# Graph network kernel: the first scaling of a dense chunk on VectorE instead of ScalarE in the message stage

### Which function is being tuned?

```python
edge_index = jnp.stack([src, dst])
x = _layernorm(x + _L0_gnn_ref(x, src, dst, ...), axis=-1)   # attention layer
x = _layernorm(x + _L1_gnn_ref(x, edge_index, edge_weight, ...), axis=-1)

# _L1_gnn_ref
em = jnp.concatenate([x[src], x[dst]], axis=-1)
em = relu(layer_norm(em @ msg_w + msg_b, msg_g, msg_beta)) * edge_weights[:, None]
msgs = segment_sum(em, dst, num_segments=num_nodes)
messages = msgs / (counts + 1e-08) * valid
gate = sigmoid(x @ gate_w + gate_b)
h_new = relu(layer_norm(jnp.concatenate([x, messages], axis=-1) @ upd_w + upd_b, upd_g, upd_beta))
return gate * h_new + (1.0 - gate) * x
```

### Which lines change?

In the message stage the scaling of the chunk's 8 tiles by ScalarE (8 instructions of 128x128) is replaced by one VectorE multiplication of 128x1024, whose second operand is the 8 factors of each partition, each broadcast over 128 columns. It stands on VectorE after the statistics of the second norm and before the shift of the edge messages. TensorE waits on VectorE's semaphore for it.

```diff
+            def dve_scale(self, dve, step, n):
+
+                x_of, k, lag, items = self.sets[n]
+                dve.wait_ge(self.s_rstd, self.count(step))
+                xb, p = x_of(step.back(lag)), self.parts
+                r = self.r[0:p, step.ring(2), self.at[n]:self.at[n] + k].rearrange("p (k a) -> p k a", a=1)
+                nc.vector.tensor_tensor(xb, xb, r.to_broadcast([p, k, F]), ALU.mult).then_inc(self.s_done_v[n], 1)
...
                     if chunk.back(2).on(CHUNKS):
                         dense.dve_mix(dve, chunk.back(2))
                         norm2.dve_stats(dve, chunk.back(2))
+                    if chunk.on(CHUNKS):
+                        norm1.dve_scale(dve, chunk, 0)
                     if old.on(EG):
                         msg.shift(nc.vector, old)
...
                     if new.on(EG):
                         msg.act_copy_group(act, new, 0)
-                    if chunk.on(CHUNKS):
-                        norm1.act_scale(act, chunk, 0, range(T))
                     if new.on(EG):
                         msg.act_copy_group(act, new, 1)
...
                     if chunk.on(CHUNKS):
-                        pe.wait_ge(norm1.s_done_a[0], chunk.n + 1)
+                        pe.wait_ge(norm1.s_done_v[0], chunk.n + 1 - PART_A)
                         dense.pe_transpose(pe, chunk)
```

### What did one profiled run look like?

One profiled execution on the slowest core, in us unless ns is written; L12 is line 12 of the kernel. 1 busy time (PEld: TensorE's weight loads), 2 busy tenths in 40 slices (PEclk: granted clock), 3 DMA queues, 4 the chain that ended last, 5 costly groups with the idle time before them and its releaser, 6 DMA issues. The chain is left out here.

```text
span 2610.8 us, 38460 instructions
## 1 busy us (share of the span) xinstructions
PE 1497.4 (57%) x7126; PEld 1203.8 (46%) x7126; DVE 2097.6 (80%) x5882; ACT 1725.3 (66%) x7133; POOL 1543.3 (59%) x1313
## 2 busy tenths in 40 slices
PE   0388888888888710000026665656666666477775
PEld 0367666676677610000014444444444444366664
DVE  5477777777777779999937888889888888798986
ACT  0377777777777600188847777777777777577775
POOL 0477777767676735000048766676676673188887
PEclk9856556656565655555556766667676677677776
DMA  8434444444443300055565666556555553343342
GB/s 169 130 114 128 129 128 127 130 127 128 127 128 116 102 7 0 28 166 170 169 167 130 155 151 155 140 148 156 142 151 150 153 140 90 106 111 105 107 109 55
DMA packets 188766, 322.60 MB, mean 124 GB/s; under 512 B 77962, under 2 KB 85608, under 8 KB 188080
## 3 DMA queue, kind: packets, MB, share of 16 engines
q1 hardware_dynamic: 101380, 231.98, 28.4%
q0 software_dynamic: 87200, 88.94, 16.9%
HBM read 167.73 MB, written 128.18 MB: 113 GB/s over the span
## 5 line engine op out<-in xcount | busy, mean ns | idle before, releaser
L837 POOL DMA_INDIRECT arena<-in_x,idx x400 | 568.6, 1421 | 153.4 <-issue 106.6
L631 PE MATMUL bank<-w_ut,arena 128*128 128x129 f32 (+1 forms) x1968 | 447.9, 364 | 0.0
L601 PE MATMUL bank<-ident,arena 128*128 128x128 f32 (+1 forms) x1184 | 238.7, 347 | 325.6 <-ACT arena L507 269.2
L470 DVE BATCH_NORM_STATS2 norm_st<-arena 128x6 f32<-128x256 f32 (+1 forms) x1084 | 387.2, 417 | 33.6 <-DMA arena<-in_x 24.3
L540 ACT ACTIVATE arena<-arena,norm_nb,norm_r 128x128 f32<-128x128 f32 (+1 forms) x990 | 401.0, 481 | 15.3 <-DVE norm_nb L514 15.3
L617 ACT ACTIVATE arena<-bank 128x512 f32<-128x512 f32 (+1 forms) x296 | 169.7, 590 | 324.2 <-PE bank L601 305.3
L631 PEld LDWEIGHTS bank<-w_ut,arena 128*128 128x128 f32 (+1 forms) x1968 | 344.9, 248 | 77.8 <-issue 63.7
L601 PEld LDWEIGHTS bank<-ident,arena 128*128 128x128 f32 (+1 forms) x1184 | 180.1, 182 | 344.6 <-ACT arena L507 270.4
L1291 POOL DMA_INDIRECT edge_feat<-x_rows,idx x200 | 283.9, 1419 | 61.0 <-issue 59.8
L1518 POOL DMA_INDIRECT out_rows<-arena,idx x200 | 270.6, 1353 | 78.2 <-issue 71.5
L1291 POOL DMA_INDIRECT edge_feat<-g_rows,idx x200 | 252.5, 1263 | 92.9 <-POOL idx L1285 47.5
(11 more groups left out here) (239 smaller groups left out, 4037.3 us busy)
## 6 DMA issues: line engine op xcount, KB each, us to landing
out_rows<-arena SPq DMA_DIRECT2D x98, 512.0 KB
arena<-c_rows SPq DMA_DIRECT2D x50, 512.0 KB, 4.5
arena<-in_x POOLq DMA_DIRECT2D x50, 512.0 KB
arena<-in_x SPq DMA_DIRECT2D x48, 512.0 KB
xs_rows<-arena SPq DMA_DIRECT2D x50, 224.0 KB
xd_rows<-arena SPq DMA_DIRECT2D x50, 224.0 KB
arena<-xd_rows SPq DMA_DIRECT2D x50, 224.0 KB
g_rows<-arena SPq DMA_DIRECT2D x50, 224.0 KB
```

The costliest lines, as they stand in the source:

```text
L470: ins = V.bn_stats(pair.rearrange("p k s -> p (k s)"), x_of(step.back(lag))[:, t:t + 2, :].rearrange("p k f -> p f k"))
L601: ins = nc.tensor.transpose(bank[self.t_banks[g]][:, t * p:(t + 1) * p], rows[:, t, :], ident[0:p, 0:p])
L631: ins = nc.tensor.matmul(self.h(it, t, self.width), self.xt[par][:, t * p:(t + 1) * p], self.wx[:, 0:self.width], start=False, stop=last a ...
L837: nc.gpsimd.indirect_dma_start(out=rows2[:, p2, k * F:(k + 1) * F], out_offset=None, in_=x, in_offset=bass.IndirectOffsetOnAxis(ap=idx2[:, ...
```

### How fast was the old version?

| what | value |
|---|---|
| median of 3 runs | 2613.96 us (2604.6 to 2619.52) |
| the profiled execution: its own time / its span | 2612.46 us / 2610.8 us |
| granted TensorE clock, mean over the span | 0.645 |
| busy over the span: PE, DVE, ACT, POOL | 1497.4, 2097.6, 1725.3, 1543.3 us |
| busy from 1600 to 1800 us (message stage): PE, DVE, ACT, POOL | 123.20, 168.83, 151.87, 138.69 us of 200 |
| DMA share and rate from 1600 to 1800 us | 0.57, 147 GB/s |

### What did the forecast say?

It took a ScalarE and TensorE loop to bound the message stage before, VectorE after. Waits of -68.3 us plus 60.5 us of work gave -8 us; 7 us of waits staying left 2613 us, no change that counts, between 2597 and 2632.

### Did it help?

The kernel needs nearly the same time, 0.39% less.

The changed kernel takes 2605.56 us (median of 6 runs, 2600.52 to 2608.99); the kernel before, measured again with it, 2613.15 us (6 runs). The ratio is 0.9961, 95% interval 0.9944 to 0.9979, so about 10 us less, between 5 and 15; the difference of the medians is 7.6 us.

What follows compares the result with a forecast made beforehand.

Steps and rivals of the forecast that it cites:

- A ring set the step before, not VectorE: Message stage: ScalarE's copies and scalings with TensorE's work set the 17.2 us step; VectorE idles 68.3 us in 42 steps.
- Without the scalings the ring is 1.1 us a step shorter, 55 us in all: Message stage: ScalarE's second copy starts about 1.1 us sooner, its loop with TensorE falls to some 16.1 us; 50 steps, 55 us.
- VectorE's new work is 60.5 us: Message stage: 50 broadcast multiplications of 128x1024 at 1.21 us each add 60.5 us, against 68.3 us of usable waits.
- VectorE is full afterwards and sets the step: Message stage after the change: VectorE's step is longer than the ScalarE and TensorE loop of some 16.1 us, so VectorE ends last.
- VectorE's own step: VectorE's time per message-stage step after the change: 17.2 - 1.6 + 1.2 = 16.8 us.
- Of the waits 7 us stay: VectorE's waits at the block ends and the message stage's start: 7 us of them assumed to remain.
- -8 us with every wait gone: Message stage sum: 68.3 us of VectorE waits removed, 60.5 us of new work added, giving -8 us.
- The way to the slower side, that half of the waits stay: Message stage: half of VectorE's 68.3 us remain, new work outweighs the rest, about 2640 us; slower by over 0.5%: chance 0.22.

### Why was the prediction right, and where its sizes were off?

The change moved eight scalings of a dense chunk (2.43 us a step) off ScalarE and put one multiplication of 128x1024 on VectorE, in each of 50 steps. The main cause of the small gain, 2613.15 to 2605.56 us (ratio 0.9961, 0.9944 to 0.9979): the new VectorE work went into time that VectorE spent waiting for ScalarE, and used up nearly all of it. The wait for the factors of the edge group fell from 68.9 to 3.4 us, and the stops at the ends of the unrolled blocks from 24.5 to 20.7 us. Over the 49 steps of the message stage VectorE's idle time as a whole fell by 68.3 us (136.9 to 68.5) and its busy time rose by 61.7 us (718.4 to 780.1): the stage became 6.6 us shorter (855.2 to 848.6).

- **A ring set the step before, not VectorE: right.** In the ring ScalarE copies one transposed edge operand, does the eight scalings, and copies the other, for which TensorE's edge products wait. With one more such multiplication on VectorE and the scalings left on ScalarE, the kernel kept its time (ratio 1.0001, 0.9971 to 1.0031), so VectorE was not the limit. With the scalings only moved behind the second copy, no engine's work changed, and the kernel became 22 us faster (0.9917, 0.9873 to 0.9961), so their place in the ring was what cost.
- **Without the scalings the ring is 1.1 us a step shorter, 55 us in all: about twice what the stage gave.** With the scaling left out on both engines the time fell by 33 us (0.9875, 0.9827 to 0.9923), and the stage by 24.4 us, half a microsecond a step; with the scalings moved behind the copy the stage fell by 25.1 us. ScalarE's second copy did come sooner after TensorE's transposes, by 1.06 us in the step that was looked at and by 1.2 us in the mean. The prediction had carried TensorE's durations over unchanged, and they grew: in the stage its granted clock fell from 0.68 to 0.57 in the changed kernel and to 0.63 with the scalings merely moved. In the latter kernel the eight transpose instructions of the dense chunk, which ScalarE's copies wait for, went from 297 to 378 ns each, 0.65 us a step (before, then moved, both from 1420 to 2190 us):

```profile
L601 PE MATMUL bank<-ident,arena 128*128 128x128 f32 x352 | 60.2, 297 | 32.2 <-ACT arena L617 32.2
L601 PE MATMUL bank<-ident,arena 128*128 128x128 f32 x360 | 84.2, 378 | 46.4 <-ACT arena L617 46.4
```

  1.1 - 0.65 = 0.45 us is about what remained. That the clock took the other half fits these rows; no run held the clock and took the scalings out, so it is argued and not shown. Another part may be steps that the ring didn't set: with the scalings moved, VectorE waited for the edge group's factors in only 35 of 50 steps. The error hardly entered the forecast, because in the changed kernel VectorE ended last.
- **VectorE's new work is 60.5 us: right to about 1 us.** The 50 multiplications took 1.226 us each instead of the 1.21 us assumed, and the busy time rose by 61.7 us over the 49 steps.
- **VectorE is full afterwards and sets the step: right.** With the multiplication done twice a step the kernel took 39 us more than the changed one, TensorE waited 128.3 us for VectorE, and VectorE waited 0.9 us for ScalarE's factors of the edge group. VectorE's own step had been put at 16.8 us; the changed kernel's mean step is 17.3 us (848.6 / 49), of which 0.4 us are the block-end stops.
- **Of the waits 7 us stay: too dark.** 3.4 us of the wait for the edge group's factors stayed, and the block-end stops took 20.7 us instead of 24.5 us. The forecast had -8 us with every wait gone and took 7 us of it back, which gave 2613 us; 2605.56 us were measured. The 7 us were a guess that no row gave, and the interval of the gain, 5 to 15 us, is wider than they are; that the time came out so near the forecast is in part luck.
- **The way to the slower side, that half of the waits stay: didn't happen.** It would have needed waits bunched in few steps. In the kernel before, 36 of the 50 steps had a wait for the edge group's factors longer than the 1.14 us that one more multiplication adds from start to start; 7 had a shorter one, and 7 had none.

### What carries over to other kernels?

An engine's wait in a steady loop is room for work up to its length per step, and past it the engine sets the pace: the gain of a move is the smaller of what the ring gives up (here some 25 us of the stage) and what the receiver still has to spare (here 68.3 us of idle time gone less 61.7 us of work, 6.6 us). Before work is moved to another engine, look whether it can stand elsewhere on its own: here moving the scalings by one place in ScalarE's order gave 22 us (0.9917, 0.9873 to 0.9961), and moving them to VectorE gave 10 us (0.9961, 0.9944 to 0.9979); the intervals touch, and the stage was 25.1 us shorter against 6.6 us. When a wait on TensorE is shortened, don't carry its matmul durations over; read the granted clock of the new trace.

### What did the runs show of the hardware?

**TensorE's clock was lower wherever its wait before the edge products was shorter.** That wait was 85 to 86 us in the first two kernels named here and 34.7 us in the other four. Clock means from 1454 to 2054 us: 0.68 before, 0.69 with only VectorE's work added; 0.63 with the scalings moved behind the copy, 0.62 with them left out, 0.57 in the changed kernel, 0.59 with the multiplication twice. The two levels are full (1.00, 2.4 GHz) and half (0.50, 1.2 GHz). In the kernel before, the clock was full for a part of 47 of the 49 steps, in the changed kernel for a part of 25. In this step of the kernel before it rises after the edge products (2 us windows; busy PE, PEld, DVE, ACT, POOL, then clock, DMA share, GB/s):

```profile
1613.00:1615.00 2.00, 2.00 (x12) 2.00 (x11) 1.97 (x9) 0.49 (x3) 1.65 (x2) 0.50 0.84 248
1615.00:1617.00 2.00, 1.40 (x9) 1.16 (x8) 2.00 (x10) 0.57 (x1) 1.70 (x2) 0.81 0.35 56
1617.00:1619.00 2.00, 1.92 (x12) 1.34 (x12) 0.40 (x3) 1.22 (x5) 1.49 (x2) 1.00 0.25 47
```

In this step of the kernel after, at the same place, it stays at half:

```profile
1607.00:1609.00 2.00, 2.00 (x12) 2.00 (x11) 1.81 (x6) 0.11 (x1) 1.70 (x2) 0.50 0.88 171
1609.00:1611.00 2.00, 1.46 (x7) 1.06 (x6) 2.00 (x7) 0.50 (x1) 1.70 (x2) 0.50 0.74 189
1611.00:1613.00 2.00, 1.66 (x6) 0.93 (x6) 1.97 (x11) 0.80 (x3) 1.41 (x2) 0.50 0.25 41
```

Over the stage TensorE's products of the dense chunk took 440 ns each instead of 315 ns, so TensorE was busy in a larger share of it (452.94 of 600 us against 371.87). Whether the shorter wait lowers the clock or something that goes with it does, and why the clock stays low, is open. The clock goes with the time of one and the same kernel too: of 13 executions of the kernel before, the five with a mean clock over the span of 0.634 to 0.638 took 2625.51 to 2628.45 us, the eight with 0.640 to 0.650 took 2606.33 to 2619.67 us.

**VectorE and GpSimd hold each other up.** GpSimd's first copy of four indices a step took 255 ns in the mean before and 730 ns after (1420 to 2190 us):

```profile
L1284 POOL COPY idx<-g_idx 125x4 int32 (+1 forms) x44 | 11.2, 255 | 92.3 <-PE bank L601 92.3
L1292 POOL COPY idx<-g_idx 125x4 int32 (+1 forms) x44 | 32.1, 730 | 27.9 <-PE bank L609 27.3 <-issue 0.3
```

In the kernel after it ends with VectorE's new multiplication in 29 of 48 steps, as here:

```profile
1587.09 1.23 DVE L516 TENSOR_TENSOR arena<-arena,norm_r 128x1024 f32<-128x1024 f32 x1
1587.59 0.77 POOL L1292 COPY idx<-g_idx 125x4 int32 x1
```

The multiplication ends at 1588.32, the copy at 1588.36. The other way round, VectorE's small operation that grew from 209 to 382 ns in the mean ended with a gather of GpSimd in each of the 23 steps in which it took over 300 ns, as here (1700.08 and 1700.11):

```profile
1698.90 1.21 POOL L1299 DMA_INDIRECT edge_feat<-g_rows,idx  x1 [0.30 <-issue]
...
1699.48 0.60 DVE L672 TENSOR_SCALAR dense_scal<-dense_scal 128x8 f32<-128x8 f32 x1
```

The Trainium skill, SBUF — State Buffer, section "SBUF: two separate sides", says that the two engines share one pair of ports and that whichever instruction starts first holds the pair to its end while the other is fully blocked; on VectorE's side this goes for operations in a two-port mode, or with two inputs from this memory against a GpSimd operation that reads it. Both pairs of ends, within 0.04 us, agree with that. The small operation cost VectorE 7.6 us more over 44 steps (16.8 us busy instead of 9.2), but the operation of the same form two lines further on took 3.2 us less (7.8 instead of 11.0), so the net is about 4 us. With the multiplication done twice the small operation took 192 ns, part of why the second one cost less than its duration.
